# Routing steps of a query tile spread over 13 attention heads, not 16, in a fused attention and expert kernel

**Trace summary.** How to read it: one execution, slowest core, us unless ns; L and a number is a source line. 1 busy time by engine, 2 the same in 40 slices (tenths; PEclk the granted TensorE clock), 3 DMA queues, 4 the chain that set the end, 5 groups by cost and what they waited for, 6 DMA issues and landing times. The chain is left out here.

```text
span 583.7 us, 13075 instructions
## 1 busy us (share of the span) xinstructions
PE 532.2 (91%) x4057; PEld 492.5 (84%) x4057; DVE 418.1 (72%) x1249; ACT 360.7 (62%) x862; POOL 184.1 (32%) x406
## 2 busy tenths in 40 slices
PE   5979999999999999999999999999999998159983
PEld 4756999898899899898999899999999997149873
DVE  3357776878889788798897897878888885324332
ACT  2147555567677776776777677676767665226551
POOL 3124211141223322323323313413332334624433
PEclk9679999999999999999999999999999999559998
DMA  8392989481001011011011011011011100065550
GB/s 253 77 176 48 276 194 262 116 253 37 18 26 42 8 34 42 6 36 42 6 37 42 4 37 42 7 38 42 17 28 40 42 7 1 12 205 171 182 205 5
DMA packets 41758, 45.51 MB, mean 78 GB/s; under 512 B 3381, under 2 KB 32607, under 8 KB 41564
## 3 DMA queue, kind: packets, MB, share of 16 engines
q1 hardware_dynamic: 39304, 41.33, 27.3%
q0 software_dynamic: 1792, 3.15, 1.8%
q10 hardware_dynamic: 596, 0.20, 0.2%
HBM read 12.93 MB, written 13.60 MB: 45 GB/s over the span
## 5 line engine op out<-in xcount | busy, mean ns | idle before, releaser
L1231 PE MATMUL O<-V,pT 128*128 128x128 f32 (+1 forms) x1600 | 205.5, 275 | 0.9 <-DVE y_row L921 0.8
L1231 PEld LDWEIGHTS O<-V,pT 128*128 128x128 f32 (+1 forms) x1600 | 191.1, 192 | 1.9 <-issue 1.6
L473 ACT ACTIVATE pT<-PT 128x640 f32<-128x640 f32 x160 | 112.0, 700 | 31.6 <-PE PT L1215 30.9
L465 ACT ACTIVATE prob<-stage,rmax 128x577 f32<-128x577 f32 x160 | 123.3, 771 | 2.5 <-DVE rmax L903 1.4
L903 DVE CUSTOM_DVE_ANT_0 stage<-SL,stage 128x577 f32<-128x577 f32 x160 | 120.7, 754 | 1.1
L896 DVE TENSOR_SCALAR stage<-SL 128x577 f32<-128x577 f32 x160 | 119.7, 748 | 1.7 <-PE SL L1201 1.5
L1201 PE MATMUL SL<-KHL,QS 128*128 128x290 f32 x320 | 119.3, 387 | 1.6 <-DVE KHL L888 1.5
L1215 PE MATMUL PT<-ident,prob 128*128 128x128 f32 (+1 forms) x800 | 115.3, 275 | 1.1 <-ACT V L457 0.6
L921 DVE SCALAR_TENSOR_TENSOR y_row<-O,rden,y_row 128x128 f32<-128x128 f32 x160 | 56.1, 351 | 70.0 <-PE O L1231 64.9
L1215 PEld LDWEIGHTS PT<-ident,prob 128*128 128x128 f32 (+1 forms) x800 | 93.4, 142 | 2.9 <-issue 2.9
L1201 PE MATMUL SL<-KHL,QX 128*128 128x290 f32 x320 | 91.0, 298 | 0.0
(11 more groups left out here) (187 smaller groups left out, 673.4 us busy)
## 6 DMA issues: line engine op xcount, KB each, us to landing
QX<-QS SPq DMA_DIRECT2D x40, 256.0 KB, 3.4
rows_by_expert<-blank SPq DMA_DIRECT2D x8, 1254.0 KB, 13.2
V<-stage SPq DMA_DIRECT2D x25, 322.0 KB, 2.6
stage<-in_x_dram SPq DMA_DIRECT2D x12, 196.0 KB
stage<-in_L_ffn_W_dram SPq DMA_DIRECT2D x1, 2048.0 KB, 11.5
stage<-in_L_tok_W_dram SPq DMA_DIRECT2D x1, 1176.0 KB, 6.0
V<-rows_by_expert SPq DMA_DIRECT2D x17, 66.0 KB, 1.9
h_row<-in_txt_dram SPq DMA_DIRECT2D x4, 256.0 KB, 7.2
```

The costliest lines, as they stand in the source:

```text
L465: nc.scalar.activation(prob[:, g % 2, :], score[:, g % 2, :], ACT.Exp, bias=rmax[:, g % 2:g % 2 + 1], scale=-1.0, accum_out=den[:, g % 4:g ...
L473: nc.scalar.activation(pT[:, g % 2, :], PTf[:, 0:NT * P], ACT.Copy).then_inc(pt_evac, 1)
L1231: last = nc.tensor.matmul(O[:, 0:D], pT[0:n, g % 2, t * P:(t + 1) * P], Vt[b % 2][0:n, t, h * D:(h + 1) * D], start=(t == 0), stop=(t == NX))
```

**Timings so far.**

- median of 3 runs: 584.63 us (580.62 to 585.59)
- profiled execution: 585.34 us, span 583.7 us
- granted TensorE clock, mean: 0.958
- busy PE, DVE, ACT, POOL: 532.2, 418.1, 360.7, 184.1 us

**Reference program.**

```python
h = concat([tokens(x), txt], axis=1)                      # (4, 577, 128)
h = h + attention(layernorm(h), Wq, Wk, Wv, Wo, bo, gamma, beta)   # 8 heads, ends in a layernorm
#   scores = where(scores == 0, -1e9, q k / 8); y = softmax(scores) v Wo + bo + x
#   attention = (y - mean(y)) * rsqrt(var(y) + 1e-6) * gamma + beta
xt = layernorm(h).reshape(-1, 128)
logits = xt @ Ws + bs                                     # 8 experts
probs = softmax(logits); route = argmax(probs)
out = h + expert[route](xt) * max(probs)                  # gelu(xt W1 + b1) W2 + b2
```

**Change tried.** Nine constants and the order of GpSimd's loop are changed. Statistics and aggregate of a tile now share a step, right behind its last head; so do scaling and residual, and the second statistics with their aggregate. Between the second statistics and the turning of the normalised tile there are 4 heads instead of 3. In GpSimd's loop two powers for later batches' normalisation come after the older tile's expert choice.

```diff
-    STATS, POWER, SCALE, RESIDUAL, STATS3, POWER3 = 2, 3, 4, 5, 6, 7
-    TURN, ROUTE, NEGATE, HIGHEST, RANK, FIND = 10, 11, 12, 13, 15, 16
+    STATS, POWER, SCALE, RESIDUAL, STATS3, POWER3 = 1, 1, 2, 2, 3, 3
+    TURN, ROUTE, NEGATE, HIGHEST, RANK, FIND = 7, 8, 9, 10, 12, 13
     END = LAST + FIND + 1
...
                 if r == 0:
                     power_of_variance(2)
                     pack_pixels(3)
+                if r < TILES:
+                    add_beta(r)
+                    power(0, r)
+                if r >= 1:
+                    mark_largest(r - 1)
+                    choose_expert(r - 1)
+                if r == 1:
+                    power_of_variance(3)
                 if r == NX - 1:
                     power_of_variance(4)
                 if r == NT + NX - 1:
                     power_of_variance(5)
-                if r < TILES:
-                    add_beta(r)
-                    power(0, r)
-                if r == 1:
-                    power_of_variance(3)
-                if r >= 1:
-                    mark_largest(r - 1)
-                    choose_expert(r - 1)
                 if r < TILES:
                     power(1, r)
                     third_normalisation(r)
```

**Outcome.** The edit cost 2.5% of the run time.

The changed kernel takes 598.63 us (median of 4 runs, 595.16 to 602.36) against 584.75 us before (median of 4): ratio 1.0253, 95% interval 1.0158 to 1.0347. It is slower by 13.9 us. The executions of one kernel differ with the mean clock granted to TensorE: the changed kernel took 595.2 and 595.6 us at 0.976, and 602.4 and 601.7 us at 0.957 and 0.960. At like clocks the change costs about 16 us. The direction was forecast; the size, 590.5 us, was not: the time was expected to rise by 6 us and rose by more than twice that.

A forecast was written before the change was run, and what follows sets the result against it. TensorE was taken to set the attention's pace, with VectorE's masked maximum close behind. From 584.6 us, 7.6 us lost in the attention less 1.5 us at the end gave 590.7 us; predicted 590.5 us, range 580 to 599 us.

The forecast's parts named there:

- The direction: Whole kernel: expected to become slower, at 590.5 us; chance 0.47 of slower by over 1%.
- TensorE would wait for the maximum two heads after a tile's end: Attention, head +2: VectorE's maximum comes 1.3 us later, less 0.30 us of slack, so TensorE waits 1.0 us per tile.
- the heads +4 to +8, made lighter, would give back 0.6 us per tile: Attention, heads +4 to +8: with less VectorE work there, perhaps 0.6 us of small delays per tile are won back.
- Net 0.4 us for 19 tiles, 7.6 us: Whole attention: 1.0 us of waiting less 0.6 us given back per tile, over 19 tiles, costs 7.6 us.
- the end after the last head would be 1.5 us shorter: After the last head: GpSimd's older scatter and beta addition now lie inside the attention, taking 1.5 us off the end.
- The strongest way to the other side: Heads +4 to +8: unseen delays of ScalarE and TensorE freed, offsetting the loss at +2; 583 us, or about 580 us.

The follow-up runs named there:

- the kernel with only the first half of the change: Kernel before with only statistics, aggregate, scaling, residual and second statistics moved to +1 to +3, turning to finding left at +10 to +16: 596.27 us, ratio 1.0207.

**Why the prediction was wrong in its size.**

Below, +1, +2 and so on count the heads behind a tile's last one, and a TensorE step is the time from one head's first scores matmul to the next head's.

**The main cause.** The change puts more VectorE work, 1.15 us in the tile traced, before the masked maximum of head +2, in a stretch where VectorE has no idle time, because it also makes the next queries' low parts there (the query subtraction, 1.41 us at +1). TensorE needs that maximum before it may write further scores, so it waits for it once per tile in most tiles. Five measurements show it. The TensorE step that ends with this wait, +2, went from 3.00 to 3.94 us in the middle batches and from 2.67 to 3.82 us in four tiles of the last, and the attention from 449.7 to 466.8 us. With only the statistics, scaling and residual steps drawn together, and TensorE's and ScalarE's order as before, the kernel took 596.27 us (ratio 1.0207). With most of the query subtraction left out, the changed kernel took 586.04 us (1.0017 of the kernel before), while the same cut in the kernel before gave 582.10 us (0.9972); between these two the change costs 6.0 us of attention instead of 17.1 us. With 0.6 us of useless VectorE work added to the kernel before, the time rose by 0.9% when it stood two heads after a tile's end and by 0.16% (interval from -0.2% to 0.5%) when it stood eight heads after it.

The rows in which VectorE adds a head to the row sum show the stretch best, for they hold its idle time. One tile of the kernel before, heads +1, +2, +3, +4 and +8 and the next tile's +1:

```profile
355.15 0.35 DVE L921 SCALAR_TENSOR_TENSOR y_row<-O,rden,y_row 128x128 f32<-128x128 f32 x1 [1.25 <-PE O L1231]
...
358.69 0.35 DVE L921 SCALAR_TENSOR_TENSOR y_row<-O,rden,y_row 128x128 f32<-128x128 f32 x1
...
360.84 0.35 DVE L921 SCALAR_TENSOR_TENSOR y_row<-O,rden,y_row 128x128 f32<-128x128 f32 x1 [0.26 <-PE O L1231]
...
363.90 0.35 DVE L921 SCALAR_TENSOR_TENSOR y_row<-O,rden,y_row 128x128 f32<-128x128 f32 x1
...
374.31 0.35 DVE L921 SCALAR_TENSOR_TENSOR y_row<-O,rden,y_row 128x128 f32<-128x128 f32 x1 [1.35 <-PE O L1231]
...
377.37 0.35 DVE L921 SCALAR_TENSOR_TENSOR y_row<-O,rden,y_row 128x128 f32<-128x128 f32 x1 [1.25 <-PE O L1231]
```

And heads +1, +3 and +8 and the next +1 after the change:

```profile
361.40 0.35 DVE L921 SCALAR_TENSOR_TENSOR y_row<-O,rden,y_row 128x128 f32<-128x128 f32 x1 [1.41 <-PE O L1231]
...
367.90 0.35 DVE L921 SCALAR_TENSOR_TENSOR y_row<-O,rden,y_row 128x128 f32<-128x128 f32 x1
...
381.28 0.35 DVE L921 SCALAR_TENSOR_TENSOR y_row<-O,rden,y_row 128x128 f32<-128x128 f32 x1 [1.27 <-PE O L1231]
384.50 0.35 DVE L921 SCALAR_TENSOR_TENSOR y_row<-O,rden,y_row 128x128 f32<-128x128 f32 x1 [1.41 <-PE O L1231]
```

The waits in brackets stand before the addition of their head. Before, VectorE had 0.26 us to spare at +3 and 1.3 us each at +8 and +1; the change uses up the first and leaves the others. No VectorE work was moved to +8, where VectorE has room; the finding of places was even moved away from it, to +5.

**Point by point.**

- That TensorE would wait for the maximum two heads after a tile's end, 1.3 us of added work less 0.3 us of slack, 1.0 us per tile: right. The added work came to 1.15 us, of it 0.54 us between the zero marks and the maximum of +1 and 0.59 us between those of +2. The step grew by 0.94 us in the middle batches, and by 1.15 us in four tiles of the last. In those there was no slack: with 0.58 us of useless VectorE work added at +2 of the kernel before, the step grew by 0.57 us there and by 0.30 us in the middle batches.
- That the heads +4 to +8, made lighter, would give back 0.6 us per tile: this is the step that failed. With only the statistics, scaling and residual steps drawn together and TensorE's order as before, the steps behind +2 gave back 0.15 us at +3 and 0.04 us at +6 and lost 0.15 us at +4 and 0.02 us at +5, so 0.02 us in all. Even the 0.15 us at +3 is no relief from lighter heads, for the kernel with useless work at +2, in which no head was lighter, gave back 0.13 us at the same step. The kernel before had shown why: TensorE waited for the maximum only 2.4 us in 370 us, so lighter VectorE steps had no wait to shorten. In the full change steps +3, +6 and +7 do lose 0.58 us, but the routing and ranking matmuls moved from +3 and +7 to +0 and +4, where 0.17 and 0.34 us were added. Net, those five steps give back 0.07 us.
- Net 0.4 us for 19 tiles, 7.6 us: should have been near 0.9 us. From the first scores to the last, the attention lost 17.1 us. The forecast's own terms without the give-back are 19 x 1.0 - 1.5 = 17.5 us, near to the 16 us between executions at like clocks; the medians, 13.9 us apart, have a lucky share in them, as two of the changed kernel's four executions ran at a mean granted clock of 0.976.
- That the end after the last head would be 1.5 us shorter, since GpSimd takes up the last variance sooner: right. From the last addition to the first normalised row tile it went from 20.29 us to 18.58 us, 1.7 us; VectorE's wait for GpSimd's power went from 2.37 to 0.81 us.
- The strongest way to the other side, hidden delays freed in the lighter heads +4 to +8: it didn't occur, for the same reason as the give-back.

With statistics, scaling and residual alone drawn together the attention lost 9.7 us. The other 7.3 us come from drawing forward turning, routing, negating, highest expert, ranking and finding; no run tested these one by one. They divide evenly over the four batches (1.8, 1.6, 1.8 and 2.0 us), and in the middle batches step +2 alone grew by the further 0.38 us, while the seven others together came out 0.04 us shorter. The negated logits and the highest expert stand before the maximum of +2 (they put off what follows them by 0.19 and 0.09 us: 362.80 to 362.99, 367.13 to 367.22), so they are the likely part. That this part too passes through VectorE's dense stretch is shown for the middle batches, where with the query subtraction cut in both kernels 0.9 us of the change's 8.7 us is left. Why 3.7 us stay in the first batch and 1.9 us in the last is open.

The Trainium skill (Perfetto Trace Analysis, Identifying the Most-Contended Engine) takes the engine of highest occupancy as the one to optimise first, and judges TensorE by how much of its peak it uses and by the busy share of its weight loads, not of its matmuls; in its section Optimization Strategy it adds that the most-contended engine can change over time within a kernel. The trace of the kernel before agrees with the second: over the span TensorE's weight loads are busy 84% and VectorE 72%, and yet from the addition of head +1 to the last operation of +7, in the tile shown, VectorE's longest idle time is 0.26 us.

**What to carry to other kernels.**

Before small operations are drawn together between the steps of a pipeline, list for each step the idle time of the engine that does them, and put them where that engine waits for others; its mean share of busy time says nothing on this, as 0.6 us per tile cost 4.5 us of attention at one head and 0.7 us at another. Count a relief only where the engine that sets the pace is seen to wait for the engine relieved. Moving work from in front of a deadline to behind it helps only if there is a gap before the next deadline: here the changed kernel with the routing steps put behind each head's maximum took 602.17 us, against 598.63 us with them in front.

**What the runs showed of the hardware.**

- On VectorE an operation that waits for the one just before it starts later than one that doesn't. In the changed kernel scaling and residual, where the second needs the first's result and waits for it, are 0.45 us apart from start to start (366.42 to 366.87); residual and the highest expert, which are independent, 0.26 us (366.87 to 367.13). Statistics and aggregate in one head are 0.31 us apart, while three independent statistics operations start 0.19 us apart. The Trainium skill (VectorE: DVE Perf Modes, The DRAIN you can't avoid) measured no extra cost of a semaphore, the counter that operations wait on, behind each of eight chained copies. Here need and wait come together, so no run tells which of them costs the 0.19 and 0.12 us.
- So small dependent operations cost more VectorE time drawn together than spread. From a head's zero marks to its maximum it is 0.78 us with nothing between (355.42 to 356.20 in the kernel before), 0.87 us with the statistics, 0.79 us with the aggregate, and 1.10 us with both (362.27 to 363.37 in the kernel with only the first half of the change). Apart they add 0.10 us, together 0.32 us.
- The same kernel's time varied by 1.5% from one execution to the next (578.84 to 587.36 us for the kernel before, 19 runs), and went with the mean granted clock: 579 us at 0.969, 584.7 to 587.4 us at 0.953 to 0.956. In the profiled pair the first scores came 4.8 us apart, with granted clocks of 0.83 and 0.99 in the first 30 us.
